# Cross-attention with 32-bit probabilities turned once by TensorE, a softmax in two key blocks, and fp16 pairs for queries, keys and values

**Profiler page.** One profiled execution on the slowest core, in us unless ns is written; L12 is line 12 of the kernel. 1 busy time (PEld: TensorE's weight loads), 2 busy tenths in 40 slices (PEclk: granted clock), 3 DMA queues, 4 the chain that ended last, 5 costly groups with the idle time before them and its releaser, 6 DMA issues.

```text
span 2605.1 us, 49291 instructions
## 1 busy us (share of the span) xinstructions
PE 2534.3 (97%) x16994; PEld 2082.6 (80%) x16994; DVE 1992.9 (77%) x2810; ACT 1724.3 (66%) x2473; POOL 107.4 (4%) x123
## 2 busy tenths in 40 slices
PE   8999999979999999999999999999999999998996
PEld 6888878858888888888888888888888888887774
DVE  4334411179999999999999999999999999975776
ACT  4333222338888888888888888888888888884231
POOL 1000001140000000000000000000000000002100
PEclk9999999989999999999999999999999999999997
DMA  8676556431111202111121111202111120106331
GB/s 283 213 246 215 187 148 195 147 105 40 56 49 49 69 26 79 45 49 57 37 79 39 55 49 49 69 25 79 45 49 57 37 79 20 46 22 216 101 93 33
DMA packets 154957, 230.45 MB, mean 88 GB/s; under 512 B 13412, under 2 KB 111748, under 8 KB 154916
## 3 DMA queue, kind: packets, MB, share of 16 engines
q1 hardware_dynamic: 144388, 192.54, 22.7%
q0 software_dynamic: 10528, 37.37, 4.6%
HBM read 133.36 MB, written 96.52 MB: 88 GB/s over the span
## 4 chain that ended last, share of the span: by engine, by line
PE 72%; DVE 4%; DMA 2%; issue 1%; ACT 1%; POOL 0%; SPq 0%; DVEq 0%; ACTq 0%; POOLq 0%
PE out_acc L829 27%; PE scores L852 24%; PE probs_t_psum L842 17%; PE attn_acc L1439 4%; DMA raw_area<-heads_scratch 2%; DVE piece_mins L938 1%; DVE probs_lo L962 1%; PE gate_up_psum L1413 1%; DVE probs_hi L958 1%; DVE o_split L1378 0%; PE down_psum L1426 0%; ACT o_split L1225 0%; PE q_t_psum L1403 0%; DVE abs_max L1290 0%; DVE work L1295 0%
## 5 line engine op out<-in xcount | busy, mean ns | idle before, releaser
L900 ACT ACTIVATE probs_t<-probs_t_psum 128x1024 fp32r<-128x1024 f16 (+1 forms) x960 | 933.0, 1029 | 267.0 <-PE probs_t_psum L842 267.0
L829 PE MATMUL out_acc<-probs_t,values_area 128*128 128x512 f32 (+1 forms) x2880 | 798.4, 410 | 0.0
L852 PE MATMUL scores<-keys_area,queries_area 128*128 (+1 forms) x3072 | 698.9, 376 | 18.6 <-ACT probs L909 12.8
L852 PEld LDWEIGHTS scores<-keys_area,queries_area 128*128 128x128 f32 x3072 | 573.7, 190 | 147.0 <-ACT probs L909 14.3
L938 DVE TENSOR_REDUCE piece_mins<-scores 128x1 f32<-128x1024 f32 (+2 forms) x768 | 567.7, 795 | 114.6 <-PE scores L852 114.6
L909 ACT ACTIVATE probs<-scores,row_shift 128x1024 f32<-128x1024 f32 (+1 forms) x512 | 525.9, 1033 | 73.6 <-DVE row_shift L943 73.6
L829 PEld LDWEIGHTS out_acc<-probs_t,values_area 128*128 128x128 f32 (+1 forms) x2880 | 503.1, 189 | 85.5
L962 DVE SCALAR_TENSOR_TENSOR probs_lo<-probs,row_factor,probs_hi 128x1858 f16<-128x1858 f32 x256 | 555.6, 2170 | 9.0
L842 PE MATMUL probs_t_psum<-ident,probs_hi 128*128 128x128 f16 (+1 forms) x3840 | 489.8, 221 | 0.3 <-ACT probs_t L900 0.3
L842 PE MATMUL probs_t_psum<-ident,probs_lo 128*128 128x128 f16 (+1 forms) x3840 | 484.2, 219 | 0.0
L842 PEld LDWEIGHTS probs_t_psum<-ident,probs_hi 128*128 128x128 f16 (+1 forms) x3840 | 366.6, 99 | 97.9 <-issue 70.9
(11 more groups left out here) (156 smaller groups left out, 1770.4 us busy)
## 6 DMA issues: line engine op xcount, KB each, us to landing
keys_area<-keys_scratch SPq DMA_DIRECT2D x32, 929.0 KB, 6.0
values_scratch<-wo_area SPq DMA_DIRECT2D x56, 512.0 KB
keys_scratch<-wo_area SPq DMA_DIRECT2D x48, 512.0 KB
values_area<-values_scratch SPq DMA_DIRECT2D x64, 384.0 KB, 3.3
queries_scratch<-q_rows SPq DMA_DIRECT2D x32, 512.0 KB, 2.9
queries_area<-queries_scratch SPq DMA_DIRECT2D x64, 256.0 KB, 2.7
heads_scratch<-out_rows SPq DMA_DIRECT2D x64, 256.0 KB, 2.0
raw_area<-heads_scratch SPq DMA_DIRECT2D x64, 256.0 KB, 2.7
```

Source lines behind the costliest of these rows:

```text
L829: last = nc.tensor.matmul(oacc[:], vs[0:n, c, a, :], pt[0:n, c % PT, b, :], start=c == 0 and k == 0, stop=c == CHUNKS - 1 and k == 2)
L852: last = nc.tensor.matmul(sc[:, n, 0:cols], qs[i.par][:, u // 2, a, (u % 2) * P:(u % 2 + 1) * P], rhs, start=k == 0, stop=k == 2)
L900: nc.scalar.activation(pt[0:n, c % PT].rearrange("p h n -> p (h n)"), tb[0:n, c % TB, :], ACT.Copy).then_inc(e_done, 1)
```

**Starting point.**

| What | before |
|---|---|
| median time | 2603.2 us |
| the profiled execution's span | 2605.1 us |
| TensorE matmul busy, whole span | 97% |
| VectorE, ScalarE busy, whole span | 77%, 66% |
| 1200 to 1320 us (inside `attend`): PE busy | 120.00 us |
| 1200 to 1320 us: VectorE, ScalarE busy | 110.21, 99.69 us |
| 1200 to 1320 us: granted TensorE clock | 1.00 of full |
| 0 to 600 us (`project`): PE busy | 569.43 us |
| chain that ended last: out_acc, scores, probs_t_psum | 27%, 24%, 17% of the span |

**Computes.**

```python
# x (4,256,512), ctx (4,1601,512); 32 query heads, 4 key/value heads, head size 128
def cross_attention(latents, context, Wq, Wk, Wv, Wo):
    hidden = concatenate([context, latents], axis=1)          # 1857 keys
    q = (latents @ Wq).reshape(b, 256, 4, 8, 128)
    k = (hidden @ Wk).reshape(b, 1857, 4, 128)
    v = (hidden @ Wv).reshape(b, 1857, 4, 128)
    scores = einsum("bqhgd,bkhd->bhgqk", q, k) / sqrt(128)
    attn = softmax(scores, axis=-1)
    out = einsum("bhgqk,bkhd->bqhgd", attn, v)
    return out.reshape(b, 256, 4096) @ Wo

x = x + cross_attention(layernorm(x), ctx, Wq, Wk, Wv, Wo)
x = x + int8_swiglu_ffn(layernorm(x))                         # untouched by the change
```

**Modification.** Keys and values go to scratch as plain 32-bit numbers with the largest magnitude of each batch; queries go there as scaled fp16 pairs. `attend` splits keys and values into scaled fp16 pairs when it loads them (9 such steps on ScalarE and 9 on VectorE per 4 groups), and its loops are unrolled. The scores lie in two PSUM tensors of two banks (keys 0 to 1023, and the rest), each with a minimum, shift and exponential of its own. The unnormalised 32-bit probabilities are turned as they are, 4 transposes per chunk in place of 8; ScalarE writes the fp16 high part of the turned chunk from PSUM, and VectorE the low part. The products of the two key blocks are taken out apart, each times its row factors, and GpSimd adds them; the factors are worked out on GpSimd, ScalarE and VectorE and spread over all partitions by a store and a broadcast load. All transposes of a unit stand among its value products.

```diff
-        pf = sb("probs", [P, 2, KCOLS], F32)
-        ph = sb("probs_hi", [P, 2, UNITS, KCOLS], F16)
-        pl = sb("probs_lo", [P, 2, UNITS, KCOLS], F16)
-        PT = 5
-        pt = sb("probs_t", [P, PT, 2, 512], F32R)
-        sc = stack.enter_context(nc.psum_tensor("scores", [P, 4, 512], F32))
-        tb = stack.enter_context(nc.psum_tensor("probs_t_psum", [P, TB, 1024], F16))
+        ks = sb("keys_pair", [P, 2, 2, KCOLS], F16)
+        vs = sb("values_pair", [P, 2, 2, CHUNKS, D], F16)
+        pf = sb("probs", [P, 2 * UNITS, KCOLS], F32)
+        pt = sb("probs_t", [P, PT, 2, 512], F16)
+        sa = stack.enter_context(nc.psum_tensor("scores_a", [P, 1024], F32))
+        sb_ = stack.enter_context(nc.psum_tensor("scores_b", [P, 1024], F32))
+        tb = stack.enter_context(nc.psum_tensor("probs_t_psum", [P, TB, 512], F32))
...
+TURNS = ((0, 0, 3), (0, 0, 4), (0, 0, 4), (0, 0, 4))
...
         def _(pe):
+            def turn(m, u):
+                g, c = m // CHUNKS, m % CHUNKS
...
+                    wait(pe, lo_done, m - TB + 1)
+                n = rows_of(c)
+                ins = nc.tensor.transpose(tb[0:n, m % TB, u * P:(u + 1) * P], pf[:, UNITS * (g % 2) + u, c * P:c * P + n], ident[:])
...
+            def products(ms, turned):
+                done = 0
+                for m in ms:
...
+                    pe.wait_ge(lo_done, m + 1)
...
+                        wait(pe, b_taken, g)
+                    if c == HALF:
+                        pe.wait_ge(a_taken, g + 1)
+                    for k, (a, b) in enumerate(PAIRS):
+                        last = nc.tensor.matmul(oacc[:], vs[0:n, j % 2, a, c, :], pt[0:n, m % PT, b, :],
+                                                start=c in (0, HALF) and k == 0, stop=c in (HALF - 1, CHUNKS - 1) and k == 2)
...
+                        if done < UNITS * len(turned):
+                            turn(turned[done // UNITS], done % UNITS)
+                        done += 1
+                turn_after(turned, done)
...
         def _(act):
-                nc.scalar.activation(pt[0:n, c % PT].rearrange("p h n -> p (h n)"), tb[0:n, c % TB, :], ACT.Copy).then_inc(e_done, 1)
+            def hi_part(m):
...
+                nc.scalar.activation(pt[0:n, m % PT, HI, :], tb[0:n, m % TB, :], ACT.Copy, scale=P_SCALE).then_inc(hi_done, 1)
...
         def _(dve):
-            def hi_part(i, u):
-                nc.vector.tensor_scalar(ph[:, i.par, u, :], pf[:, u % 2, :], rk[:, u % 2:u % 2 + 1], None, ALU.mult).then_inc(hi_done, 1)
-            def lo_part(i, u):
-                nc.vector.scalar_tensor_tensor(out=pl[:, i.par, u, :], in0=pf[:, u % 2, :], scalar=rk[:, u % 2:u % 2 + 1],
-                                               in1=ph[:, i.par, u, :], op0=ALU.mult, op1=ALU.subtract).then_inc(lo_done, 1)
+            def least_a(n):
...
+                nc.vector.tensor_reduce(mins[:, n % 2, 0:1], sa[:], AX.X, ALU.min).then_inc(amin_done, 1)
...
+                nc.vector.tensor_scalar(shift[:, g % 2, u, 0:1], mins[:, n % 2, 0:1], sh.score_scale[:, n // (HEAD * KVH):n // (HEAD * KVH) + 1], None,
+                                        ALU.mult).then_inc(ashift_done, 1)
+            def lo_part(m):
...
+                dve.wait_ge(hi_done, m + 1)
+                nc.vector.scalar_tensor_tensor(out=pt[0:n, m % PT, LO, :], in0=tb[0:n, m % TB, :], scalar=P_SCALE, in1=pt[0:n, m % PT, HI, :],
+                                               op0=ALU.mult, op1=ALU.subtract).then_inc(lo_done, 1)
...
+            def take_a(g):
...
+                nc.vector.tensor_tensor(oa[:, g % 2].rearrange("p (u q) -> p u q", u=UNITS), oacc[:].rearrange("p (u q) -> p u q", u=UNITS), factors(g, 0),
+                                        ALU.mult).then_inc(a_taken, 1)
...
+            def group(i):
+                n, m = UNITS * i, CHUNKS * (i - 1) - LO_LAG
+                lo_part(m)
+                lo_part(m + 1)
+                least_a(n)
+                lo_part(m + 2)
+                least_b(n)
+                lo_part(m + 3)
+                lo_part(m + 4)
+                row_inverse(i - 1)
+                take_b(i - 2)
+                least_a(n + 1)
...
         def _(pool):
+            def add_blocks(g):
+                pool.wait_ge(b_taken, g + 1)
+                nc.gpsimd.tensor_tensor(oa[:, g % 2], oa[:, g % 2], ob[:, g % 2], ALU.add).then_inc(o_added, 1)
```

More of the change, by code:

```diff
@@ L26 @@
 BLOCKS = CTX // 512
-EARLY = 6
+EARLY = 5
+TOP = 2.0 ** 14
+GROUPS = B * KVH * 4
+UNITS = 4
 EPS = 1e-5
@@ L56, in __init__ @@
+        self.tops = sb("scales", 2 * B, F32)
+        self.fits = sb("scales_inverse", 2 * B, F32)
+        self.q_top = sb("query_scale", 1, F32)
+        self.q_fit = sb("query_fit", 1, F32)
+        self.score_scale = sb("score_scales", 2 * B, F32)
         self.o_ld, self.o_st = [sem(f"heads_loaded{p}") for p in range(2)], [sem(f"o_stored{p}") for p in range(2)]
-        self.k_ld, self.q_ld = sem("k_loaded"), [sem(f"q_loaded{p}") for p in range(2)]
-        self.q_hi, self.q_lo = sem("q_hi"), sem("q_lo")
@@ L59, in __init__ @@
-        self.v_ld = [sem(f"v_loaded{k}") for k in range(5)]
+        self.q_ld = [sem(f"q_loaded{p}") for p in range(2)]
+        self.k_first = sem("first_k_loaded")
+        self.scales_done = sem("scales_done")
         self.q_st = [sem(f"q_stored{p}") for p in range(2)]
[L62 to L66, removed]
@@ L103, in project, with v_scale, v_fit, k_fit @@
-def project(nc, sem, sh, x, ctx_t, wq, wk, wv, k_scr, v_scr, q_scr):
+    def v_scale(self, b):
+        return self.tops[:, b:b + 1]
+    def v_fit(self, b):
+        return self.fits[:, b:b + 1]
+    def k_fit(self, b):
+        return self.fits[:, B + b:B + b + 1]
+    def early_wo(self, n):
+        return self.keys[:, n * 4 * HID:(n + 1) * 4 * HID] if n < 4 else self.queries[:]
+FIRST_LOADS = 2
+def first_load(eng, sh, n, k_scr, q_scr):
+    if n == 0:
+        eng.dma_start(sh.kraw, k_scr[0, 0]).then_inc(sh.k_first, 16)
+    else:
+        eng.dma_start(sh.q16[:, 0], q_scr[0, 0:2].rearrange("a p n -> p a n")).then_inc(sh.q_ld[0], 16)
@@ L187, in order @@
         def order(last):
-            return [("out", 0), ("ln", 0), ("hidden", 2), ("out", 1), ("hidden", XB), ("tail" if last else "next", 0), ("out", 2),
-                    ("wq" if last else "next", 1), ("out", 3)]
+            return [("out", 0), ("wq_max", 0), ("ln", 0), ("hidden", 2), ("out", 1), ("wq_max", 1), ("hidden", XB), ("tail" if last else "next", 0), ("out", 2),
+                    ("wq_max", 2), ("wq" if last else "next", 1), ("out", 3), ("wq_max", 3)]
         block = stack.enter_context(nc.Block())
@@ new lines, in attend @@
+        apart = sb("shifts_apart", [P, UNITS], F32)
+        below = sb("shifts_below", [P, UNITS, 2], F32)
+        fall = sb("block_factors", [P, UNITS, 2], F32)
+        part = sb("block_sums", [P, UNITS, 2], F32)
+        tot = sb("row_sum", [P, UNITS], F32)
+        inv = sb("row_inverse", [P, UNITS], F32)
+        rf = sb("row_factor", [P, 2, 2, UNITS], F32)
+        sa = stack.enter_context(nc.psum_tensor("scores_a", [P, 1024], F32))
+        sb_ = stack.enter_context(nc.psum_tensor("scores_b", [P, 1024], F32))
@@ L685, in lin, with chunks @@
[L685 to L703 removed]
+        def chunks(first, count):
+            return [m for m in range(first, first + count) if 0 <= m < CHUNKS * GROUPS]
@@ L705, in attend, with first_turn @@
+        def first_turn(i, u):
+            return CHUNKS * (i - 1) + sum(sum(TURNS[k]) for k in range(u))
         block = stack.enter_context(nc.Block())
@@ new lines, in row_sums, with row_factors @@
+            def row_sums(g):
+                pool.wait_ge(fall_done, g + 1)
+                pool.wait_ge(eb_done, UNITS * (g + 1))
+                wait(pool, inv_done, g)
+                nc.gpsimd.tensor_tensor(part[:], fall[:], sums[:, g % 2], ALU.mult).then_inc(part_done, 1)
+                pool.wait_ge(part_done, g + 1)
+                nc.gpsimd.tensor_tensor(tot[:], part[:, :, 0], part[:, :, 1], ALU.add).then_inc(tot_done, 1)
+            def row_factors(g):
+                pool.wait_ge(inv_done, g + 1)
+                wait(pool, r_st, 16 * (g - 1))
+                for k in range(2):
+                    nc.gpsimd.tensor_tensor(rf[:, g % 2, k], fall[:, :, k], inv[:], ALU.mult).then_inc(rf_done, 1)
@@ L728, in attend @@
+            for i in range(GROUPS + 2):
+                if 0 <= i - 1 < GROUPS:
+                    shifts_below(i - 1)
+                    row_sums(i - 1)
+                    row_factors(i - 1)
+                if i >= 2:
+                    add_blocks(i - 2)
+                if i >= 4 and i % 4 == 0 and i // 4 - 1 < EARLY:
+                    early_wo(i // 4 - 1)
+        k_rows = k_scr.rearrange("b g p n -> (b g) p n")
         v_rows = v_scr.rearrange("b g c p n -> (b g) c p n")
@@ L795, in _ @@
-            for par in range(2):
-                sp.wait_ge(sh.q_st[par], 16 * (HEADS // 2 + 1))
-            turn_of(0, 1, first=True)
```

(171 more changed lines are left out.)

620 lines of the change are left out of this document (305 added, 315 removed).

**Effect.** New time over old: 1.033, so slower.

The kernel after takes 2691.5 us against 2605.2 us for the kernel before on the same chip: a ratio of 1.033, 95% interval 1.031 to 1.0349. The profiled execution has a span of 2691.9 us at a mean granted clock of 0.987, the same clock as before.

The account below looks back on a forecast made before the run. TensorE was taken to bound `attend`, VectorE close behind: a group falls from 27.3 to 26.2 us, 1.1 us in each of 64, saving 70 us, against some 10 us at the seams: 2543 us, 2475 to 2615 us in 8 of 10.

Parts of the forecast that it names:

- TensorE's own work: In `attend`, per group: scores 9.3 us, products 9.6, transposes 6.5, together 25.4 us, at best 1.9 us less than before.
- the base: In `attend` before the change: a group takes 27.3 us, from 66 copies of turned chunks in 120 us, 15 to a group.
- The step that failed: In `attend`: some of VectorE's waits reach TensorE, making a group 26.2 us, 1.1 us saved in each of 64.
- VectorE's terms: In `attend`, per group: minima 8.9 us, low parts 10.3, takings-out 1.4, shifts 1.8, splitting keys and values 1.4: about 24 us.
- The way named for a slower end: In `attend`: nearly full VectorE holds back turned chunks and score buffers; group 28 us, about 2660 us; chance of slower 0.23.
- The seams: At `attend`'s seams: some 10 us lost to maxima, scales, first key and value split, and last group's low parts without scores.

**Why the prediction was wrong.**

The forecast was 2543 us, faster; the kernel took 2691.5 us.

**The main cause.** A unit is 128 query rows, and a group four units; a chunk is 128 keys of a group's probabilities, which TensorE turns, and of which ScalarE then makes the high part and VectorE, after it, the low part. In the kernel after, TensorE turns all chunks of a unit behind the unit's scores, while ScalarE, which works strictly through its program, has the high parts of three or four of those chunks ahead of the exponential of the unit's second key block. So that exponential starts 4 to 6 us after its scores are done, and TensorE, which has one buffer for the scores of each block, waits for it: 8.2 us of 120 us are listed for that wait, and from start to start it costs 2.7 us of a group of 29.1 us, with another 0.8 us for the exponential of the first block. VectorE's program has one or two of the chunks ahead of the minimum as well, but the minimum was done 0.2 to 1.1 us before ScalarE came to the exponential. Shown by undoing it: with TensorE's order alone changed, so that two of a unit's chunks are turned among the score matmuls, the kernel took 2467.0 us, 225 us less, and TensorE waited for nothing in the same 120 us; that time is below the range the study itself had set for this run, 2490 to 2560 us. With the transposes left in their place and the other engines' chunk work one chunk later, it took 2545.9 us, and the wait for the exponential was 0.2 us. The rest of the redesign is a gain: with its transposes spread, it is 5.3% faster than the kernel before (ratio 0.9468, 0.9446 to 0.949).

**TensorE's own work was sized right.** The step said that halving the transposes brings nothing, since a 32-bit one takes twice the time of a 16-bit one, that 16-bit products come 0.213 us apart in place of 0.25, and that a group needs 25.4 us. A product took 0.22 us and a transpose 0.11 us, and with the transposes spread the group took 25.6 us. Only the base was small: 27.3 us for a group before came from counting 66 copies in 120 us, and over all products it was 27.6 us. The Trainium skill's page "TensorE: Matmul & The Clock Gate", section "Back-to-back issue gap", gives 512 columns divided by 2.4 plus 2.5 ns for the distance of two single matmuls at full clock, an estimate of 216 ns. The trace of the kernel after agrees with it: six score matmuls from 1211.22 us took 1.47 us, a last one of 0.38 us among them, so 0.218 us apart. For a stream of loads and matmuls the same section of the Trainium skill gives about 131 ns with 512 columns, which this stream does not show.

**The step that failed** was the wait: the prediction let some of VectorE's waits reach TensorE, gave them 0.8 us a group (26.2 us against 25.4), and had no term for ScalarE. TensorE lost 3.5 us a group, and for ScalarE's exponentials: the group took 29.1 us, and 25.6 us with the same operations and the transposes spread; of the waits listed between 566 and 2400 us, 142.1 us were for exponentials and 3.9 us for VectorE's low parts. The predicted step came from sums of busy time. The sums could not have told it: VectorE's terms were nearly right (minima 1.21 and 1.02 us, low parts 0.69 us, shifts 0.21 us; only the takings-out cost 1.06 us and not 0.7 us). What decided was the order within a unit: which chunk stands ahead of which exponential, and when TensorE turns it. The programs of all three engines could be read in the change before it ran.

**The way named for a slower end** was a group of 28 us and 2660 us, from a VectorE so full that it holds back the buffers. The size was near, and the single score buffers were indeed where TensorE stood; the reason was not right: VectorE was busy for 94.7 us of 120 us, less than the 110.2 us of before, and 106.5 us in the kernel that took 2467.0 us.

**The seams** were given 10 us. The stage ahead of the attention grew by 1.5 us and the one behind it by 6.7 us, which is 8.2 us. That the sum comes near is partly luck, since the prediction named work ahead of the first scores and in the last group, and most of the 8.2 us lies behind the attention; why is not shown. That the first product comes 16.4 us sooner after the first score was not foreseen.

**A theory of the study that fell.** It said that changing the order of both other engines, the exponentials and minima ahead of the chunk work, would free TensorE. That kernel took 2771.9 us: TensorE's wait for exponentials went to none, and 12.8 us of 120 us of waiting for low parts came instead. With the chunks turned late, either the exponential or the chunk's two parts come late; turning some early, or using them a chunk later, is what loosens both.

**Open.** ScalarE's queue held the second exponential last in every unit looked at; how much would be left for VectorE's late minimum once ScalarE came in time is not settled. With the minimum alone moved ahead, the shift was ready 1.6 to 3.7 us before the exponential and the time was 2709.8 us, so the minimum was not what held it there; with the exponentials alone moved ahead the kernel took 3311.6 us. With the chunk work one chunk later, 4.1 us of 120 us of waiting for low parts were left, and no run takes these away with the transposes in their place. Whether queues in a third order would beat 2467.0 us was not tried: with 25.6 us a group against the 25.4 us of TensorE's own work there is little left in this stage.

**What to carry to other kernels.**

When one engine's program is regrouped, walk through one round of the programs of the engines that feed on it: for each instruction on the way back (here the exponential that frees the score buffer), find the last one ahead of it in its own queue and when that one's input is made. Busy shares of 70 to 90% said nothing of this here; falling busy times on every large engine in a longer kernel were its mark, and the list of waits named both ends of it. Try spreading the producing work (transposes) evenly through the round before reordering the consumers: here the first gave 225 us, and the second moved one consumer forward and another one back.

**What the runs showed of the hardware that was not expected.**

With ScalarE's order alone changed, TensorE's granted clock fell again and again: the mean over the span was 0.932, where the kernel after and the other five had 0.987. Windows of that kernel (span of the window; busy us of PE, PEld, DVE, ACT, POOL with counts; clock, DMA share, GB/s):

```profile
1280.00:1285.00 5.00, 4.26 (x25) 2.38 (x24) 3.80 (x6) 2.11 (x4) 0.00 (x0) 1.00 0.00 0
...
1305.00:1310.00 5.00, 2.83 (x10) 1.04 (x11) 2.73 (x5) 2.72 (x7) 0.40 (x2) 0.86 0.00 0
1310.00:1315.00 5.00, 4.33 (x15) 2.31 (x14) 2.78 (x5) 2.15 (x4) 2.37 (x4) 0.50 0.34 76
```

At 0.50 the clock is at its lower level, 1.2 GHz of 2.4; in the 5 us in which it began to fall TensorE was busy for 2.83 us. Part of that kernel's 3311.6 us may be this clock; an estimate from the two means, 0.055 of the span of 3309.1 us, puts it at 180 us at most, of the 620 us that it took more than the kernel after.

The time to load 128 x 128 weights differs by type: 0.098 us for the 16-bit values and queries, 0.141 us for the 32-bit probabilities and 0.19 us for the 32-bit operands of the products before. Whether the load sets the pace of the products is not shown: the six products of 1.65 us before had a first distance of 0.32 us and then 0.23 to 0.24 us, which makes the mean of 0.25 us, against 0.22 us now, and both loads are shorter than these distances.
